# A graph network's first edge stage: turned one-hots from one spreading product and two ScalarE passes instead of four transpositions

**Trace summary.** One profiled execution on the slowest core, in us unless ns is written; L12 is line 12 of the kernel. 1 busy time (PEld: TensorE's weight loads), 2 busy tenths in 40 slices (PEclk: granted clock), 3 DMA queues, 4 the chain that ended last, 5 costly groups with the idle time before them and its releaser, 6 DMA issues.

```text
span 1935.9 us, 31743 instructions
## 1 busy us (share of the span) xinstructions
PE 1663.9 (86%) x7457; PEld 1069.2 (55%) x7457; DVE 1485.5 (77%) x4831; ACT 841.7 (43%) x2285; POOL 1354.3 (70%) x1390
## 2 busy tenths in 40 slices
PE   7989999689989999997877888878688888888886
PEld 3546555456556655554444445554466566665564
DVE  8999977467477877647888888888577777777776
ACT  3422566245445555445655555555123222232322
POOL 0177777577777777756777777777577777777774
PEclk9989999699989999998999999999777877788877
DMA  6322211356556555553333333333211111111111
GB/s 219 133 72 88 72 50 56 116 142 165 158 141 161 158 149 157 153 145 104 105 106 104 105 107 105 106 105 106 61 32 34 37 34 34 34 37 34 34 34 27
DMA packets 102827, 185.01 MB, mean 96 GB/s; under 512 B 33698, under 2 KB 45324, under 8 KB 102652
## 3 DMA queue, kind: packets, MB, share of 16 engines
q0 software_dynamic: 56800, 117.38, 24.0%
q1 hardware_dynamic: 45852, 65.61, 9.7%
HBM read 126.08 MB, written 56.81 MB: 94 GB/s over the span
## 4 chain that ended last, share of the span: by engine, by line
POOL 34%; issue 12%; DMA 6%; PE 5%; DVE 2%; DVEq 0%; ACT 0%; POOLq 0%; SPq 0%; ACTq 0%
POOL arena L448 19%; POOL arena L436 14%; DMA arena<-y_rows,dst_idx 5%; PE bank L588 3%; PE bank L481 1%; DMA arena<-attention_rows,src_idx 1%; DVE acc L1195 0%; PE bank L692 0%; DVE xb L1195 0%; PE turn L481 0%; DVEq L315 0%; PE turn L498 0%; PE turn L500 0%; DMA y_rows<-arena 0%; DVE arena L1346 0%
## 5 line engine op out<-in xcount | busy, mean ns | idle before, releaser
L436 POOL DMA_INDIRECT arena<-y_rows,dst_idx x782 | 761.0, 973 | 275.1 <-issue 211.2
L588 PE MATMUL bank<-arena,hot 128*128 x1664 | 483.3, 413 | 142.9 <-DMA arena<-y_rows,dst_idx 95.5
L448 POOL DMA_INDIRECT arena<-attention_rows,src_idx x416 | 400.8, 963 | 138.1 <-issue 124.9
L588 PEld LDWEIGHTS bank<-arena,hot 128*128 128x128 f32 x1664 | 294.9, 196 | 327.9 <-issue 300.4
L1195 DVE TENSOR_TENSOR acc<-bank,acc 128x256 f32 (+1 forms) x832 | 350.7, 422 | 103.6 <-PE bank L588 75.0
L692 PE MATMUL bank<-arena,hot 128*128 128x260 f32 x832 | 328.9, 527 | 68.4 <-DVE acc L1195 67.8
L481 PE MATMUL bank<-arena,hT 128*128 128x512 f32 x700 | 333.0, 605 | 1.7 <-ACT arena L747 1.6
L424 POOL DMA_INDIRECT slots<-arena x184 | 189.9, 1032 | 145.7 <-DVE arena L1059 86.1
L692 PEld LDWEIGHTS bank<-arena,hot 128*128 128x128 f32 x832 | 184.6, 251 | 172.5 <-ACT hot L824 76.8
L1195 DVE TENSOR_TENSOR xb<-bank,xb 128x256 f32 x416 | 172.7, 415 | 61.0 <-PE bank L588 56.9
L498 PE MATMUL turn<-arena 128*128 128x416 f16 x600 | 205.8, 343 | 6.1 <-ACT arena L717 6.0
(11 more groups left out here) (232 smaller groups left out, 1977.0 us busy)
## 6 DMA issues: line engine op xcount, KB each, us to landing
y_rows<-arena SPq DMA_DIRECT2D x200, 256.0 KB, 2.6
arena<-y_rows,dst_idx POOLq DMA_INDIRECT x782, 2.9
arena<-attention_rows,src_idx POOLq DMA_INDIRECT x416, 2.4
arena<-in_L_gnn_W SPq DMA_DIRECT2D x16, 256.0 KB, 4.5
out<-arena SPq DMA_DIRECT2D x24, 128.0 KB
slots<-arena POOLq DMA_INDIRECT x184
xb<-in_x SPq DMA_DIRECT2D x1, 1280.0 KB, 9.5
xb<-in_x SPq DMA_DIRECT2D x1, 1152.0 KB
```

What stands on the lines that cost most here:

```text
L436: pool.indirect_dma_start(out=ring_rows[layer][:, c % RING, :], out_offset=None, in_=y_dram[layer], in_offset=bass.IndirectOffsetOnAxis(ap ...
L448: pool.indirect_dma_start(out=arows[:, s, :], out_offset=None, in_=tab_dram, in_offset=bass.IndirectOffsetOnAxis(ap=by_src.idx[:, c:c + 1] ...
L588: last = pe.matmul(sum_ps[p % 3][:, v * D:(v + 1) * D], hot[:, ring_slot(g, 2 * h + v), :], ring_rows[layer][:, bass.ds(places[2 * h + v], ...
```

**Timings so far.**

- time, median of 3 runs: 1937.98 us
- the profiled execution's own time: 1937.69 us
- its span: 1935.9 us
- PE, DVE, ACT, POOL busy over the span: 86%, 77%, 43%, 70%
- stage 1 loop, first and last transposition's read-out: 357.7 and 848.3 us
- first gather of stage 1, end of the last: 356.2 and 857.3 us
- first gather of stage 2: 879.75 us
- busy in 357 to 877 us: PE, DVE, ACT, POOL: 474.8, 344.3, 253.5, 381.4 us
- granted TensorE clock, 357 to 460 and 560 to 877 us: 0.83 and 1.00 of full

**Task.**

```python
def _rgcn_conv(x, W, Wroot, b, src, dst, etype):
    N = x.shape[0]
    R = W.shape[0]                       # 8 relations
    xs = x[src]
    seg = dst * R + etype
    sums = jax.ops.segment_sum(xs, seg, num_segments=N * R)
    cnt = jax.ops.segment_sum(jnp.ones_like(xs[:, 0]), seg, num_segments=N * R)
    mean = sums / jnp.maximum(cnt, 1.0)[:, None]
    mean = mean.reshape(N, R, -1)
    return x @ Wroot + b + jnp.einsum('nrd,rde->ne', mean, W)

h = jnp.maximum(_layernorm(x), 0.0)
h = jax.nn.relu(_rgcn_conv(h, W1, Wroot1, b1, src, dst, etype))
x = x + _rgcn_conv(h, W2, Wroot2, b2, src, dst, etype)
h = jnp.maximum(_layernorm(x), 0.0)
x = x + attention(h, Wg, Wl, Wr, bg, src, dst)     # four heads, softmax by src, elu
```

**Change tried.** Ahead of the stage 1 loop, four transpositions and one copy lay the chunks' node numbers out as rows, one row per group (`locT`, 104 x 512). For each group, one product with a broadcast column of the identity spreads its row to all 128 partitions; ScalarE computes the square of (node number - partition number) and then max(0, 1 - square), which is 1 where they are equal and 0 elsewhere. Both passes are over 128 x 512 elements. The one-hot `hot16` is still built by VectorE, for the weighting.

```diff
+        minus_lane = sb("minus_lane", [P, 1], F32)
...
+        locT = hots[0:GROUPS, 12 * P:14 * P].bitcast(F16)
+        squares = hots[:, 14 * P:16 * P].bitcast(F16)
...
+            for u in range(4):
+                last = pe.transpose(turn16[1][0:GROUPS, u * P:(u + 1) * P],
+                                    loc16[:, :].rearrange("p (g u) -> p u g", u=4)[:, u, :], ident16[:, :])
+            last.then_inc(loc_turned, 1)
+            pe.wait_ge(locT_done, 1)
+
+            def spread_loc(g):
+                at_least(pe, squared, g)
+                pe.matmul(perm_ps[0][:, 0:512], ident16[0:GROUPS, g:g + 1].broadcast_to([GROUPS, P]), locT[:, :],
+                          start=True, stop=True).then_inc(turnT, 1)
...
                 if s < GROUPS:
-                    turn_hot(s, turn16[0], hot_ready, (hotT_done, s), turnT)
+                    spread_loc(s)
...
+            act.wait_ge(loc_turned, 1)
+            act.activation(locT[:, :], turn16[1][0:GROUPS, 0:512], ACT.Copy).then_inc(locT_done, 1)
...
                 if s < GROUPS:
                     act.wait_ge(turnT, s + 1)
+                    at_least(act, hotT_done, s)
+                    act.activation(squares[:, :], perm_ps[0][:, 0:512], ACT.Square,
+                                   bias=minus_lane[:, 0:1]).then_inc(squared, 1)
+                    act.wait_ge(squared, s + 1)
                     at_least(act, looked, s - 1)
-                    act.activation(hotT16[:, s % 2, :], turn16[0][:, 0:512], ACT.Copy).then_inc(hotT_done, 1)
+                    act.activation(hotT16[:, s % 2, :], squares[:, :], ACT.Relu, scale=-1.0,
+                                   bias=ones[:, 0:1]).then_inc(hotT_done, 1)
                 g = s - 2
                 if 0 <= g < GROUPS:
                     act.wait_ge(picked, g + 1)
+                    act.wait_ge(hot_ready, g + 1)
...
+            link(dve.tensor_scalar(minus_lane[:, :], lane_no[:, :], -1.0, None, ALU.mult))
```

More of the change, by code:

```diff
@@ L296, in build_gnn @@
         hot_ready, turnT, hotT_done = sem("hot_ready"), sem("turnT"), sem("hotT_done")
+        loc_turned, locT_done, squared = sem("loc_turned"), sem("locT_done"), sem("squared")
         looked, multiplied, picked, hot_w = sem("looked"), sem("multiplied"), sem("picked"), sem("hot_w")
```

**Effect.** The kernel now needs 2.3% more time.

The kernel with the change takes 1984.38 us (median of 4 runs, 1980.1 to 1987.3) against 1938.81 us before (median of 4 runs): a ratio of 1.0233, 95% interval 1.0218 to 1.0248, or 45.6 us more. The span of the profiled execution grew from 1935.9 to 1982.9 us.

A forecast was written before the change was run, and what follows sets the result against it. Stage 1 was bound by GpSimd's gathers (4.82 us a group), with TensorE's loop through ScalarE close behind and overtaking them (4.97): +13 us for 22 groups, +12 for 82, +25 in all; 1962 us, between 1943 and 1982.

The forecast's parts named there:

- GpSimd's gathers set the pace before, at 4.82 us a group: Stage 1: GpSimd issues 391 gathers, one every 1.28 us, nearly without idling; TensorE is a little quicker.
- ScalarE's read-out and weighting lie on TensorE's path, with 0.16 us to spare at most: Stage 1 loop: ScalarE's 1.79 us, from reading turned one-hots to weighted one-hots, precedes TensorE's sums for the next group.
- light steps: Stage 1: steps between ScalarE's reads of turned one-hots without a tile's last piece, 4.20 us each before the change.
- The product saves TensorE 0.1 us at most: TensorE, each group: four transpositions (0.39 us together) give way to one product of the same 512 columns.
- The second pass adds 0.7 us, a light step becomes 4.8: ScalarE: one 0.60 us pass becomes two, the second waiting, overlap with one-hots lost; 4.20 + 0.7 - 0.1 = 4.8 us.
- Three light steps and a long one make 4.97 us a group: Stage 1: 19.9 us for four steps; the long one holds a tile's last piece, takes 5.5 us and hides the addition.
- The first 22 groups lose 13 us, 0.6 a group: First 100 us: at lower clock (0.83) TensorE already waits for weighted one-hots, so nearly the whole addition is paid.
- The other 82 lose 12 us: Rest of stage 1: 4.97 us a group against 4.82 for the gathers, over about 82 groups.
- The delay stays, since stage 2's gathers wait for the end of stage 1: Between stages: stage 2's gathers start only when all stage 1 sums are done, so the full +25 us remains.
- If the second pass cost 0.4 us, the gathers would hide it: Strongest opposing case, stage 1: a group takes 4.8 us, gathers still set the pace, time ends at 1936 us.
- +0.7 - 0.1: Light step in stage 1: +0.7 us for ScalarE's second pass, less TensorE's gain of 0.1 us at most.

**Why the direction was right and the size was not.**

The main cause of the loss is the second ScalarE pass in a loop that TensorE and ScalarE go round once for each of 104 groups: read-out, four weighted one-hots, TensorE's sums, the next product, the next read-out. The change lengthened that loop from 4.19 to 5.04 us; the gathers need 4.82 us a group, so TensorE, which had kept up with them, became what sets the pace of the stage. It is shown by moving, not removing: with the weighting put ahead of the two passes in each step, and the same work done, the kernel takes 1934.3 us, 0.9986 times the kernel before (interval 0.9976 to 0.9996). It is shown from both other sides too: the spreading product with one pass takes 1934.5 us, and the old transpositions with two copies take 1967.0.

Point by point:

- *GpSimd's gathers set the pace before, at 4.82 us a group.* Right. With ScalarE's read-out moved off the loop in the kernel before, the time stayed at 1937.0 us (ratio 1.0006, 0.9995 to 1.0018), and TensorE's wait for gathered rows rose from 6.6 to 14.2 us in the middle of the stage.
- *ScalarE's read-out and weighting lie on TensorE's path, with 0.16 us to spare at most.* Right, and there was nothing to spare: with the read-out moved off the path in the kernel before, light steps of 4.19 us fell to 3.83 to 3.90. The 0.16 us is the time from ScalarE's end to TensorE's start; it is 0.15 us in the kernel after too (642.83 to 642.98), where TensorE stands waiting.
- *The product saves TensorE 0.1 us at most.* It saved none: 0.38 us against 0.39, and 2.24 against 2.25 us from the start of the sums to the next read.
- *The second pass adds 0.7 us, a light step becomes 4.8.* Here the prediction failed first. The addition is 0.86 us and the step 5.03. The new passes take 0.69 and 0.72 us, not 0.60 each. The price rose with the operand: a pass over the same 512 columns with a bias from a tile takes 0.69 us out of PSUM, where a copy takes 0.60, and 0.72 us out of SBUF, where the copy takes 0.63. The page "ScalarE: Activation LUTs" of the Trainium skill, section "What ACT_TABLE_LOAD costs", says that each per-partition pointer operand adds about 93 ns; by that rule, the trace agrees: 0.09 us in both pairs. The functions differ between the pairs as well, but rows of the kernel before speak against them as the cause: a maximum without such an operand over 128 x 256 elements from PSUM takes 0.38 us, and so does a copy of the same size. Nor is it the type: a float32 copy over 128 x 512 from PSUM takes 0.60 us, as the float16 copy does.
- *Three light steps and a long one make 4.97 us a group.* It came out as 5.035, because the steps are all alike now: a step with a tile's last piece, 5.50 us in the timeline of the kernel before, is 5.05 as well (645.22 to 650.27).
- *The first 22 groups lose 13 us, 0.6 a group.* They lost 16.1 (98.97 to 115.10 us from first read to 23rd), 0.73 a group of the loop's extra 0.86. Some 2.5 us of it is TensorE's clock: from 395.3 to 409.5 us it was 0.74 of full, where the kernel before had 1.00, and two steps took 6.45 and 6.09 us in place of 5.04 (an estimate from these).
- *The other 82 lose 12 us.* This is the larger miss: they lost 27.9 (391.7 to 419.6 us over 81 intervals). The loop's length explains 5 us of the difference. The rest is time beyond the loop that the sum didn't have. Three intervals are longer than the loop, 13.25, 7.03 and 6.63 us: the first where the stage stops for the ranking of the tiles by source, the other two where the granted clock was 0.50 and eight sums took 3.77 and 3.59 us in place of 1.99. Over 5.035 each they make 11.8 us, and 81 x 5.035 + 11.8 is 419.6, all of it. The kernel before stops there as well (an interval of 13.59 us), but its TensorE, with 4.2 us steps, caught up with the gathers, which had run on into the ring: its mean interval there was 4.84, the gathers' pace with every stall in it. A loop slower than the gathers can't catch up. The kernel with the old transpositions and two copies bears this out: its loop of 4.86 us is above the gathers' pace by only 0.04, 3 us over 81 steps, yet those steps take about 14 us longer than before.
- *The delay stays, since stage 2's gathers wait for the end of stage 1.* Right: they start 45.05 us later, and the span grew by 47.0. Of this, 1.15 us comes ahead of the loop, from the transposition and copy of the node numbers, which the sum put at nothing.
- *If the second pass cost 0.4 us, the gathers would hide it.* That there is such a limit is shown, where it lies is not: 0.10 us more in the loop (4.28 us a step, the product with one pass) costs nothing that can be measured (ratio 0.9995, 0.9985 to 1.0004), 0.67 us more (4.86, two copies) costs 1.6%, 0.86 us more (5.04) costs 2.3%. No run has a loop between 4.28 and 4.86 us.

So the forecast of +25 us (1963 us by its own terms, written as 1962), with 1982 as its upper end, came out as +45.6 us. The failed steps are the term "+0.7 - 0.1" for the loop (measured +0.86 and nothing back) and the +12 us for the last 82 groups (measured +27.9), which compared a loop without stalls with a gather pace that had them absorbed. That the stop and the two steps at the lower clock make up the 11.8 us is read from the intervals of the traces; no run took the ranking away.

**What to carry to other kernels.**

Before adding work to an engine that is 43% busy, find the loop its instruction stands in: here 0.86 us in a loop of 4.2 cost 2.3%, and the same 1.4 us of passes placed after the weighting cost nothing. In an engine that serves several groups in one step, in the order of the program, put first what another engine waits for now, and last what is needed a step later.

When two paces lie close together, compare them with every stall in both. A producer with a ring hides its consumer's stalls only while the consumer is the faster of the two, so the loss starts before the paces cross: 81 steps and the 11.8 us beside them reach the 391.7 us of the kernel before at about 4.69 us a step, not at 4.82. That is an estimate from this case's sums; no run has such a loop.

**What the runs showed of the hardware.**

- A ScalarE pass over 128 x 512 whose successor waits for its result costs the loop more than its own duration: 0.60 + 0.63 us of copies put the weighting 1.16 us after the first, where it had been 0.49 after a copy of 0.60. Two passes in succession without such a wait overlap by 0.11 us (the weighting starts at 646.26, the read-out of before ends at 646.37); with it there is a gap of 0.02 to 0.03 us instead (640.88 to 640.91). The page "ScalarE: Activation LUTs" of the Trainium skill, section "What ACT_TABLE_LOAD costs", puts the overlap of successive instructions at about 93 ns; the trace agrees to 0.02 us, with 0.11.
- One float16 product with 512 columns took 0.38 us, as long as four transpositions of 128 columns each together (0.39 us): putting four short products into one gained nothing here.
- With 0.92 us of idle TensorE in most steps its granted clock stayed at 0.95 to 1.00 of 2.4 GHz in each stretch of about 100 us from 460 to 877 us, about as before (0.93 to 1.00). Twice it was 0.50, the level of 1.2 GHz: from 556.4 to 569.9 us, where TensorE waited 6.46 us for VectorE (up to 560.14), and from 713.4 to 716.6 us, at the end of a wait of 2.46 us for ScalarE. The steps there took 7.03 and 6.63 us in place of 5.04, which is 3.6 us of the loss. With the 2.5 us of the first groups the clock has a small part in the loss, some 6 of 45.6 us.
